# Exponentials straight from the scores' banks, and grouped-query scores by 32 rows, in a four-layer cross-attention kernel

## The edit

MHA: the float32 exponential is taken head by head, 16 instructions per item, directly from the scores' bank, with minus the scaled maximum plus a constant as its bias per partition. DVE forms that bias (`bias_of_m`) in place of the subtraction. The high part is a copy of the float32 exponential. A scores' bank is free after the exponential instead of after the subtraction. GQA: `k_bd` and its spreading are gone; each of the four key heads has 32 partitions of its own, and the scores are 16 matmuls of 32 rows and 77 columns, in four banks, one per key head; DVE's maxima and subtractions are four per item instead of three. The lists of steps of all four engines are in a new order, of which the start of PE's is shown last.

```diff
-        per, name = {"ct": (1, "ct_lo"), "kv": (1, "kv_lo"), "q": (1, "q_mix"), "vp": (1, "vp_copy"), "sg": (SB, "sg_sub"),
+        per, name = {"ct": (1, "ct_lo"), "kv": (1, "kv_lo"), "q": (1, "q_mix"), "vp": (1, "vp_copy"), "sg": (KVG, "sg_sub"),
...
-                     "mk": (1, "mk_lo"), "mq": (2, "mq_lo"), "v": (2, "v_copied"), "sm": (SB, "sm_sub"),
+                     "mk": (1, "mk_lo"), "mq": (2, "mq_lo"), "v": (2, "v_copied"), "sm": (SB, "pm_exp"),
...
-        k_mix = sb("k_mix", [P, S], F16)
-        k_bd = sb("k_bd", [P, KVG, S], F16)
+        k_mix = sb("k_mix", [P, 2, S], F16)
...
+        bias_m = sb("bias_m", [P, H], F32)
...
-            def scores_g(g, k):
-
-                b, (h0, h1) = bank_for("sg", g, k), HEAD_BANKS[k]
-                if k == 0:
-                    if g == 0:
-                        pe.wait_ge(sems["consts"], CONSTS)
-                    pe.wait_ge(sems["kb"], g + 1)
-                    pe.wait_ge(sems["q_mix"], g + 1)
-                    pe.wait_ge(sems["sq"], g + 1)
-                    for i in (HI, LO):
-                        pe.matmul(ring[:, b, SS_COL:SS_COL + 1], x_sp[g % 3][:, i, :], ones_h[:, :], start=(i == HI), stop=(i == LO))
+            def scores_g(g):
+
+                banks = [bank_for("sg", g, k) for k in range(KVG)]
+                if g == 0:
+                    pe.wait_ge(sems["consts"], CONSTS)
+                pe.wait_ge(sems["kv_lo"], g + 1)
+                pe.wait_ge(sems["q_mix"], g + 1)
+                pe.wait_ge(sems["sq"], g + 1)
+                for i in (HI, LO):
+                    pe.matmul(ring[:, banks[0], SS_COL:SS_COL + 1], x_sp[g % 3][:, i, :], ones_h[:, :], start=(i == HI), stop=(i == LO))
                 for r in range(R):
-                    a, e = max(h0, r * KVG), min(h1, (r + 1) * KVG)
-                    if a < e:
-                        ins = pe.matmul(ring[:, b, (a - h0) * S:(e - h0) * S], q_mix[:, r, :],
-                                        k_bd[:, a - r * KVG:e - r * KVG, :].rearrange("p g s -> p (g s)"), start=True, stop=True)
-                ins.then_inc(sems["sg_raw"], 1)
+                    for k in range(KVG):
+                        rows = slice(k * KROWS, (k + 1) * KROWS)
+                        ins = pe.matmul(ring[:, banks[k], r * S:(r + 1) * S], q_mix[rows, r, :], k_mix[rows, g % 2, :], start=True, stop=True)
+                        if r == R - 1:
+                            ins.then_inc(sems["sg_raw"], 1)
...
-            def spread_keys(g):
-
-                pool.wait_ge(sems["kv_lo"], g + 1)
-                if g:
-                    pool.wait_ge(sems["sg_raw"], SB * g)
-                width = [P, KVG, S]
-                pool.tensor_tensor(k_bd[:, :, :], k_mix[:, :].unsqueeze(1).to_broadcast(width),
-                                   group_mask[:, :].unsqueeze(2).to_broadcast(width), ALU.mult).then_inc(sems["kb"], 1)
-
...
-            def high_exponential_m(m, k):
+            def high_probs_m(m, k):
                 h0, h1 = HEAD_BANKS[k]
-                act.wait_ge(sems["sm_sub"], SB * m + k + 1)
+                act.wait_ge(sems["pm_exp"], SB * m + k + 1)
                 if m:
                     act.wait_ge(turned_m[k], 16 * m)
-                act.activation(p_parts[:, h0:h1, HI, 0:S], probs_m[:, h0:h1, :], ACT.Exp, bias=LOG_W,
-                               scale=MHA_SCALE).then_inc(sems["pm_hi"], 1)
+                high(p_parts[:, h0:h1, HI, 0:S], probs_m[:, h0:h1, :], 1.0).then_inc(sems["pm_hi"], 1)
 
             def exponential_m(m, k):
+
                 h0, h1 = HEAD_BANKS[k]
-                act.wait_ge(sems["sm_sub"], SB * m + k + 1)
-                act.activation(probs_m[:, h0:h1, :], probs_m[:, h0:h1, :], ACT.Exp, bias=LOG_W, scale=MHA_SCALE).then_inc(sems["pm_exp"], 1)
+                act.wait_ge(sems["sm_bias"], SB * m + k + 1)
+                if m:
+                    act.wait_ge(sems["pm_low"], SB * (m - 1) + k + 1)
+                for h in range(h0, h1):
+                    ins = act.activation(probs_m[:, h, :], scores_view(bank("sm", m, k), k)[:, h - h0, :], ACT.Exp, bias=bias_m[:, h:h + 1],
+                                         scale=MHA_SCALE)
+                ins.then_inc(sems["pm_exp"], 1)
...
-                if g:
-                    dve.wait_ge(sems["kb"], g)
-                mixed(k_mix[:, :], k_hi[:, :], minus_low[:, 0:1], ring[:, b, 0:S])
+                if g >= 2:
+                    dve.wait_ge(sems["sg_raw"], KVG * (g - 1))
...
+            def heads_of_group(t, k):
+                return t.rearrange("p (r g s) -> p g r s", r=R, g=KVG)[:, k]
+
+            def scores_of_group(g, k):
+                return ring[:, bank("sg", g, k), 0:R * S].rearrange("p (r s) -> p r s", s=S)
+
             def maximum_g(g, k):
-                h0, h1 = HEAD_BANKS[k]
-                dve.wait_ge(sems["sg_raw"], SB * g + k + 1)
-                dve.tensor_reduce(max_g[:, h0:h1], scores_view(bank("sg", g, k), k), AX_X, ALU.max).then_inc(sems["sg_max"], 1)
+                dve.wait_ge(sems["sg_raw"], KVG * g + k + 1)
+                if g:
+                    dve.wait_ge(sems["sg_sub"], KVG * (g - 1) + k + 1)
+                dve.tensor_reduce(heads_of_group(max_g[:, :], k), scores_of_group(g, k), AX_X, ALU.max).then_inc(sems["sg_max"], 1)
 
             def shift_g(g, k):
-                h0, h1 = HEAD_BANKS[k]
-                dve.wait_ge(sems["sg_max"], SB * g + k + 1)
+                dve.wait_ge(sems["sg_max"], KVG * g + k + 1)
                 if g and k == 0:
                     dve.wait_ge(sems["pg_low"], LG * g)
-                dve.tensor_tensor(probs_g[:, h0 * S:h1 * S].rearrange("p (h s) -> p h s", s=S), scores_view(bank("sg", g, k), k),
-                                  max_g[:, h0:h1].unsqueeze(2).to_broadcast([P, h1 - h0, S]), ALU.subtract).then_inc(sems["sg_sub"], 1)
+                dve.tensor_tensor(heads_of_group(probs_g[:, :], k), scores_of_group(g, k),
+                                  heads_of_group(max_g[:, :], k).to_broadcast([P, R, S]), ALU.subtract).then_inc(sems["sg_sub"], 1)
...
-            def shift_m(m, k):
+            def bias_of_m(m, k):
+
                 h0, h1 = HEAD_BANKS[k]
                 dve.wait_ge(sems["sm_max"], SB * m + k + 1)
                 if m:
-                    dve.wait_ge(sems["pm_low"], SB * (m - 1) + k + 1)
-                dve.tensor_tensor(probs_m[:, h0:h1, :], scores_view(bank("sm", m, k), k),
-                                  max_m[:, h0:h1].unsqueeze(2).to_broadcast([P, h1 - h0, S]), ALU.subtract).then_inc(sems["sm_sub"], 1)
+                    dve.wait_ge(sems["pm_exp"], SB * (m - 1) + k + 1)
+                dve.tensor_scalar(bias_m[:, h0:h1], max_m[:, h0:h1], -MHA_SCALE, LOG_W, ALU.mult, ALU.add).then_inc(sems["sm_bias"], 1)
...
             turn_inputs(2)
+            keys_values(0)
+            queries_g(0)
+            keys_values(1)
             turn_inputs(3)
-            keys_values(0)
-            keys_values(1)
-            queries_g(0)
-            scores_g(0, 0)
-            scores_g(0, 1)
-            scores_g(0, 2)
             queries_g(1)
+            turn_inputs(4)
+            scores_g(0)
             pick_values(0)
+            scores_g(1)
             keys_values(2)
-            turn_inputs(4)
+            pick_values(1)
             turn_inputs(5)
+            turn_inputs(6)
+            queries_g(2)
+            values_g(0)
             keys_m(0, 0)
+            turn_out_g(0)
...
```

More of the change, by code:

```diff
@@ L706, in _ @@
                     output_m(6)
+                if n == 12:
+                    queries_g(14)
+                    output_m(8)
+                if n == 14:
+                    pick_values(15)
+                if n == 15:
+                    queries_m(14, 0)
+                if n == 16:
+                    queries_m(15, 0)
+                    queries_m(15, 1)
+                if n == 17:
+                    turn_out_m(14, 1)
+                    output_m(14)
+                    weighted_m(15, 0)
+                    weighted_m(15, 1)
+                    weighted_m(15, 2)
+                if 6 <= n < 17:
+                    weighted_m(n - 3, 1)
+                if n == 3:
+                    weighted_m(0, 1)
+                if n == 4:
+                    keys_m(1, 5)
+                if n == 7:
+                    values_m(10)
+                if n == 8:
+                    output_m(4)
                 if n == 11:
                     values_m(16)
-                if 2 <= n < 13:
-                    scores_g(n + 1, 2)
+                    keys_m(3, 4)
+                if n == 12:
+                    keys_m(3, 7)
+                if n == 13:
+                    scores_g(14)
+                    values_m(19)
+                if n == 14:
+                    scores_g(15)
+                    output_m(10)
+                if n == 15:
+                    queries_m(14, 1)
+                if n < 12:
+                    keys_values(n + 2)
```

(350 more changed lines are left out.)

1308 lines of the change are left out of this document (463 added, 845 removed).

## The computation

```python
# layers 0 and 2 (GQA): 16 heads of 8, 4 key/value heads
xn = rmsnorm(x, norm_w)
q, k, v = xn @ wq, cond @ wk, cond @ wv
scores = einsum('btgrd,bsgd->bgrts', qg, k) / sqrt(8)
attn = softmax(scores)
out = einsum('bgrts,bsgd->btgrd', attn, v)
x = x + out @ wo
# layers 1 and 3 (MHA): 16 heads of 64
q, k, v = x @ Wq, ctx @ Wk, ctx @ Wv
logits = einsum('bhqd,bhkd->bhqk', q, k) * 64 ** -0.5
logits += col_bias            # -20 * (1 - mask) in the token columns of A and B
probs = softmax(logits)
x = einsum('bhqk,bhkd->bhqd', probs, v) @ Wo + bo + x
```

## The kernel as it stood

| what | us or share |
|---|---|
| time, median of 3 runs | 264.39 |
| profiled execution's own time | 263.26 |
| its span on the slowest core | 261.5 |
| PE busy | 229.9 (88%) |
| DVE busy | 228.0 (87%) |
| ACT busy | 209.2 (80%) |
| POOL busy | 208.2 (80%) |
| PE's share of the chain that ended last | 61% |
| granted TensorE clock, mean | 0.967 |

### One profiled run, no edit

The page is one execution under the profiler, slowest core; times in us unless marked ns, Lnnn a source line. Parts: engine busy times, 40 slices in busy tenths (PEclk is TensorE's granted clock), DMA queues, the critical chain, the costliest instruction groups (busy, mean ns, idle before and its releaser), DMA issues.

```text
span 261.5 us, 10670 instructions; the slowest of 8 cores (259.0 to 261.5 us)
## 1 busy us (share of the span) xinstructions
PE 229.9 (88%) x4056; PEld 195.4 (75%) x4056; DVE 228.0 (87%) x582; ACT 209.2 (80%) x450; POOL 208.2 (80%) x302
## 2 busy tenths in 40 slices
PE   1428759999869999999999999999999999889785
PEld 1317546777757979798889888978888888778684
DVE  5999869899858999999899989999999998769643
ACT  2576957999756979999998989799988898767612
POOL 6444799799982999999999999969998986757410
PEclk9999995999959999999999999999999999999889
DMA  4994568349996798899979959999699999896990
GB/s 89 232 264 138 86 177 103 22 94 180 184 201 134 136 145 160 204 166 171 169 111 115 174 84 156 136 177 130 113 139 156 137 184 169 150 144 104 170 133 20
DMA packets 118824, 37.62 MB, mean 144 GB/s; under 512 B 111955, under 2 KB 117185, under 8 KB 118773
## 3 DMA queue, kind: packets, MB, share of 16 engines
q1 hardware_dynamic: 118645, 36.93, 85.0%
q0 software_dynamic: 128, 0.00, 0.0%
HBM read 7.85 MB, written 0.52 MB: 32 GB/s over the span
## 4 chain that ended last, share of the span: by engine, by line
PE 61%; DMA 14%; ACT 7%; DVE 7%; issue 4%; POOL 4%; SPq 1%; POOLq 0%; ACTq 0%
PE ring L332 34%; DMA turned<-p_parts 8%; PE ring L526 6%; PE ring L459 5%; DMA p_tg<-p_parts_g 5%; PE ring L509 4%; PE ring L409 4%; PE ring L394 3%; POOL p_parts_g L976 2%; DMA early<-in_ctx_dram 2%; POOL p_parts L976 1%; ACT probs_m L1450 1%; PE ring L469 1%; PE ring L422 1%; PE ring L376 1%
## 5 line engine op out<-in xcount | busy, mean ns | idle before, releaser
L976 POOL TENSOR_TENSOR p_parts<-probs_m,p_parts 128x462 f16<-128x462 f32 (+1 forms) x48 | 45.4, 947 | 10.9 <-ACT probs_m L1450 10.9
L976 POOL TENSOR_TENSOR p_parts_g<-probs_g,p_parts_g 128x640 f16<-128x640 f32 (+1 forms) x32 | 43.5, 1382 | 7.5 <-ACT probs_g L1388 5.7
L332 PE MATMUL ring<-wv_m,ctx_four 128*103 128x512 f16 (+1 forms) x144 | 35.9, 387 | 0.0
L332 PE MATMUL ring<-ctx_four,wk_m 128*128 128x308 f16 x192 | 30.9, 302 | 0.7 <-DVE q_mix L1761 0.6
L1444 ACT ACTIVATE p_parts<-probs_m 128x462 f16<-128x462 f32 (+1 forms) x48 | 26.3, 552 | 4.7 <-DMA turned<-p_parts 4.7
L1949 DVE TENSOR_REDUCE max_m<-ring 128x6 f32<-128x462 f32 (+1 forms) x48 | 25.7, 578 | 2.9 <-PE ring L459 2.5
L1909 DVE TENSOR_REDUCE max_g<-ring 128x6 f32<-128x462 f32 (+1 forms) x48 | 26.8, 575 | 1.0 <-PE ring L394 1.0
L976 POOL TENSOR_TENSOR v_tile<-v_copy,v_tile 103x512 f16<-103x512 f32 (+1 forms) x24 | 27.2, 1134 | 0.0
L332 PE MATMUL ring<-v_tile,turned 77*128 77x65 f16 x576 | 22.9, 194 | 4.2 <-DMA turned<-p_parts 3.0
L1450 ACT ACTIVATE probs_m<-probs_m 128x462 f32<-128x462 f32 (+1 forms) x48 | 26.3, 551 | 0.0
L1916 DVE TENSOR_TENSOR probs_g<-ring,max_g 128x462 f32<-128x462 f32 (+1 forms) x48 | 26.3, 575 | 0.0
(11 more groups left out here) (161 smaller groups left out, 649.8 us busy)
## 6 DMA issues: line engine op xcount, KB each, us to landing
st_m<-in_L_xattn_Wk_dram SPq DMA_DIRECT2D x4, 512.0 KB, 6.2
st_m<-in_L_xattn_Wq_dram SPq DMA_DIRECT2D x2, 512.0 KB, 7.6
st_m<-in_L_xattn_Wo_dram SPq DMA_DIRECT2D x2, 512.0 KB, 9.2
k_four<-in_L_xattn_Wv_dram SPq DMA_DIRECT2D x2, 512.0 KB, 10.4
st_m<-in_L_xattn_Wv_dram SPq DMA_DIRECT2D x2, 512.0 KB, 6.2
v_fourth<-v_tile SPq DMA_DIRECT2D x8, 105.6 KB
p_tg<-p_parts_g SPq DMA_TRANSPOSE x48, 3.6
turned<-p_parts SPq DMA_TRANSPOSE x48, 4.8
```

The source lines that it names most:

```text
L332: ins = pe.matmul(out, a(x), b(y), start=(i == 0), stop=(i == len(passes) - 1))
L976: return pool.tensor_tensor(out, in_, hi, ALU.subtract)
```

## Measured

New time over old: 1.1225, so slower.

The changed kernel takes 297.81 us (median of 4 runs, 295.32 to 299.02), the kernel before beside it 264.85 us. The ratio is 1.1225, 95% interval 1.1115 to 1.1336: 12% slower, where 260.5 us had been forecast.

A forecast was written before the change was run, and what follows sets the result against it. PE was taken as first limit, DVE second, with ACT nearly meeting PE. PE's 16 x 0.25 gives 4 us, shorter waits and new orders perhaps 1 more, later bank release 1 back: 264.4 - 4, about 260.5 us; 252 to 269 in 8 of 10.

The forecast's parts named there:

- the three bias operations of an item: On DVE: three tiny bias operations plus two extra grouped-query operations per item, estimated to add 0.7 us.
- the subtractions that go: On DVE: multi-head shifts, two of 629 ns and one estimated at 470, so 1.7 us less per item.
- a 77-column exponential: On ACT: 0.12 us each, sixteen taking 1.9 to 2.0 us against about 1.3 for three, adding 0.7 us per item.
- the later release of the scores' banks: Scores' banks in PSUM are freed later, which takes back 1 us of the gain.
- the way to be slower: On ACT: exponentials with bias from memory take 0.2 us, adding 2 us per item; about 280 us, half of it 271.
- the gain of 0.25 us per item on PE: Grouped-query scores: sixteen 77-column matmuls take 0.35 us against an estimated 0.6 for five wide ones.
- The key spreading: On POOL (GpSimd): the spreading of keys goes, 0.7 us less per item.
- the 16 us of DVE time: On DVE: 1.0 us less per item, 16 us in all, of which little was to reach the end.

## Afterwards

### Why the prediction was wrong

**The main cause: a tiny DVE operation that waits for GpSimd.** The prediction put the three bias operations of an item on DVE, with two extra grouped-query operations, at 0.7 us per item, against 1.7 us for the subtractions that go, and so had DVE gain 1.0 us per item. This is the step that failed. DVE lost 25.5 us of subtractions in all, much as forecast, but the bias operations took 36.4 us and the grouped-query operations 3.2 more (53.1 to 56.3): 2.5 us per item instead of 0.7.

The bias operation reads one float32 SBUF tile and writes another. It took 153 to 172 ns when GpSimd was idle and up to 4320 ns when GpSimd was at work, 36.4 us for 48 of them where their own work is 7.2 (measured with the maxima in PSUM: 4.9 + 2.3). It stands in the middle of the softmax and of DVE's queue. ACT waited 24.8 us for the bias, and PE waited 15.2 us for the DVE operation that stood behind it; without the bias operation's wait PE's 15.2 us were gone. In the run that took 272.93 us instead of 297.81 only the place of the maxima differed, PSUM instead of SBUF: 24.9 us of the loss of 33.0. The kernel before with nothing but these 48 operations added, to a tile that nobody reads, took 289.36 us.

The trace of the kernel before already held the sign, in its first microseconds. Two DVE operations of one shape, from SBUF to SBUF, stand one behind the other (start us, length us):

```profile
13.24 0.20 DVE L1826 TENSOR_SCALAR turned<-turned 6x128 f32<-6x128 f32 x1
13.48 2.10 DVE L1827 TENSOR_SCALAR turned<-turned 6x128 f32<-6x128 f32 x1
```

```profile
13.41 0.70 POOL L1048 TENSOR_TENSOR k_bd<-k_mix,group_mask 128x308 f16<-128x308 f16 x1 [1.79 <-DVE v_gqa L1758]
14.05 1.46 POOL L1117 MEMSET p_parts<- 128x1632 f16 x1
```

The first began with GpSimd idle and took 0.20 us; the second began during GpSimd's work, took 2.10 us and ended 0.07 us after the second GpSimd instruction (15.58 against 15.51). A price for the bias operation taken from this pair would have had two values, not one.

The Trainium skill has a mechanism that fits, in "SBUF — State Buffer", section "SBUF: two separate sides": VectorE and GpSimd share a pair of ports under an exclusive lock, which a VectorE operation in a two-port mode needs, and the one that comes second is blocked until the first is done. By the Trainium skill's "VectorE: DVE Perf Modes", section "Why PSUM operands drop a tier", a PSUM operand keeps an operation out of that mode. The traces agree in what can be seen: all 48 take 130 to 166 ns with the maxima in PSUM, and of the 26 that took over 250 ns on the profiled core of the changed kernel, 21 ended 23 to 30 ns after the GpSimd instruction that was under way when they began. The mode itself stands in no trace. The other five stayed out over two to five further GpSimd instructions, which is more than that one instruction; they took 2.6 to 4.3 us each, 18.8 us of the 36.4. What decides which are kept out so long is open.

**The second cause: what an exponential per head costs on ACT.** The prediction took 0.12 us from start to start for a 77-column exponential, by a copy of 77 columns out of PSUM, so 0.7 us more per item. In the changed kernel twelve in a row take 2.69 us from the first start to the last end, and with a last one of 0.37 us (the mean length) that is (2.69 - 0.37) / 11 = 0.21 us each. This term of the sum was mis-sized by 256 x 0.09 = 23 us of ACT time. The copy had no operand from a tile; with a constant bias twelve exponentials take 1.63 us, (1.63 - 0.28) / 11 = 0.12 us each, as forecast. With the maxima in PSUM, the constant bias took the kernel from 272.93 to 259.31 us. It also bears on another term: the prediction took 1 us for the later release of the scores' banks, which now wait for the exponentials. PE waited 9.8 us for them in the changed kernel, 11.2 with the maxima in PSUM, and 0.2 with the constant bias as well. So the later release is cheap only as long as the exponentials are.

The Trainium skill's "ScalarE: Activation LUTs", "What ACT_TABLE_LOAD costs", says that each pointer operand of an ACTIVATE adds about 93 ns. These runs agree: 0.09 us between starts, and mean lengths of 367 and 278 ns with the bias from a tile and with a constant one.

**What the prediction named as the way to be slower.** It said that exponentials with a bias from memory might take 0.2 us each and gave 280 us for it. The 0.2 us came true, but its price alone, with the bias operation unhindered, was less: 272.93 us. The sum behind the 280 was itself a little high: ACT had 1.65 us of 20 free, 1.0 us per item of 12.5 us, so 2 us more per item leave 1.0 beyond the slack and not 1.3, which gives about 277 us. The other 24.9 us came from a mechanism that the prediction did not have at all, and the range of 252 to 269 us missed the time by 29 us.

**What held.** Matmuls: the sixteen grouped-query ones of 32 rows take about 0.25 us per item from the first start to the next group (166.13 to 166.38), against 0.35 forecast. The five that they replace, of which only three have 308 columns and two have 154, took 0.52 us (0.19 + 0.20 + 0.13) against 0.6. So the gain of 0.25 us per item on PE was there, though it did not reach the end. The key spreading left GpSimd, whose busy time went from 208.2 to 197.8 us.

With both costs gone and the sixteen exponentials kept, the kernel took 259.31 us, 2% below the kernel before (0.6 to 3.6%); with three wide exponentials 261.47 us, 1.4% below (0.9 to 1.9%). Both leave out the maxima of most or all heads, so neither is a finished kernel, and that they lie near the 260.5 us forecast only suggests that the rest of the sum was not far off. The new orders and the grouped-query change were worth nothing by themselves: with the old multi-head subtraction and wide exponentials in the new orders the kernel took 268.51 us, 1.8% above the kernel before. Whether that is the orders, made for another softmax, or the grouped-query part was not taken apart.

### What to carry to other kernels

Before a small DVE operation that only scales and shifts, with one SBUF input and an SBUF output, goes anywhere into a full DVE queue, look at what GpSimd does then. Its price here was the rest of the GpSimd instruction under way, and at times of several more behind it: 0.3 to 4.3 us, not its own 0.15. It also holds up all that stands behind it on DVE, even where nobody reads its result. Here it was enough to let it read from PSUM, where the scores had just been. Price an ACT instruction by one with the same kinds of operands: a bias from a tile made a 77-column exponential 0.21 us instead of 0.12, and 256 times 0.09 is 23 us of ACT time, more than the 16 us of DVE time that the change was to save.

### What the runs showed of the hardware that was not expected

- GpSimd instructions in a row can keep the DVE operation out over several of them: waits of 3.4 us (158.46 to 161.87), 3.9 us (156.39 to 160.27) and up to 4.3 us, while the GpSimd instructions within those shown take 0.4 to 1.4 us each. That is the rarer case. Of the 26 that took over 250 ns on the profiled core of the changed kernel, 21 were let in at the end of the instruction under way, in 14 cases although GpSimd went straight on; on its other cores four to six of 48 were kept out longer. All 26 ended 23 to 45 ns after the end of some GpSimd instruction.
- The wait is booked as busy time of DVE. Its share of the span in the changed kernel, 82%, hides about 29 us (36.4 - 7.2) in which it stood still; only the spread of one instruction, 153 to 4320 ns, gives it away.
- The two costs overlap only a little: 24.9 us came back with the maxima in PSUM alone, 18.5 with the constant bias alone, 38.5 with both (297.81 - 259.31), where the sum of the two is 43.4. The kernel before, run again beside each of these, had medians of 263.4 to 265.8 us, so such a difference is good to about 2 us.
- Other ACT instructions look longer in the changed kernel with no later starts. Those of 462 columns from SBUF start 0.47 to 0.48 us ahead of the next both before and after; their recorded mean went from 592 to 702 ns. It is 649 and 686 ns in the two runs with sixteen exponentials and a constant bias, and 586 to 595 in the two with three wide ones, so it goes with the many small exponentials; why is open. Mean durations of ACT alone would have told of a cost that is not there.
